# Flamingo-style gated block: the value matmuls of pair n-2 directly behind the scores of pair n

## The chip, the cores and the metric

The kernel runs on one NeuronCore of a Trainium2 chip. The metric is device microseconds of one execution; the time before is 759.59 us, the median of three runs (759.45 to 760.94). The engines are TensorE (PE in the rows; PEld is its weight load), VectorE (DVE), ScalarE (ACT), GpSimd (POOL) and SyncE (SP, which issues most loads).

## The reference

The input is x, 8 batches of 256 tokens of 128 numbers. Four sub-layers are added to it one after the other, each on a layer-normalised x and scaled by the tanh of a gate:

```python
x = x + tanh(g_xattn[0]) * L0_xattn(layernorm(x), ctx, ctx, Wq, Wk, Wv, Wo, bo, mask)   # 16 heads of 64, causal
x = x + tanh(g_ffn[0])   * L0_ffn(layernorm(x), W1, b1, W2, b2, Wr, br)                 # 8 experts, top 2
x = x + tanh(g_xattn[1]) * L1_xattn(layernorm(x), ctx, ...)                             # a small decoder layer
x = x + tanh(g_ffn[1])   * L1_ffn(layernorm(x), gate_w, w_gate, w_up, w_down)           # 8 experts, top 2
```

The change lies in the first sub-layer. There the queries come from x and the keys and values from the context; scores are scaled by 1/8, masked and causal, a softmax over 256 keys follows, then the product with the values, and the projection by Wo. Everything is float32. Products of the first projections are made from high and low parts in a rounded float32 form, three matmuls for each product.

## The kernel before, in words

The attention goes over the 8 batches in order, and in each batch over 8 pairs of heads (`hp` 0 to 7; `n = b * 8 + hp` counts pairs over all batches). The first and the last batch are written out, batches 1 to 6 are a loop on every engine. Each engine has its own instruction list, written by hand, and works it off in order; semaphores tie the lists together. No planner takes part.

A pair passes these steps, with the buffers in brackets:

- projection (`pe_proj`, L235): six matmuls give Q and K of the pair (PSUM bank `bK`); for every even pair six more (L252) give V of two pairs (`bV`). ScalarE copies them to SBUF (`act_qk` L380 to `QK`, two buffers; `act_v` L384 to `VB`).
- scores (`pe_scores`, L255): two heads by two query blocks, the causal half only, into `bS`. They wait for the QK copy and for VectorE to be done with the scores of the pair before.
- VectorE reduces each block (L516): scores with mask into `SP`, the negated maximum into `NEGM`; ScalarE takes the exponential with its row sum (L427, four blocks); VectorE takes the reciprocal (L538); GpSimd scales the rows (L558).
- transposes (`pe_transpose_probs`, L268): six, into `bT`; VectorE copies them to `PT`, one buffer for each head (`dve_probs`, L434). It makes the copies of pair n-1 behind the reciprocal of pair n.
- values (`pe_values`, L278): four matmuls of V and `PT` into `bO`. They wait for both PT copies (`pta_done`, `ptb_done`), for V, and for the copy of the previous `OT`. ScalarE copies the result to `OT` (`act_out`, L389).
- projection of OT by Wo (`pe_project`, L301), two matmuls that accumulate in `bA` over the eight pairs.

The steps of different pairs are interleaved. TensorE does in round `hp`: scores of `hp`, projection of `hp+1`, values of `hp-2`, transposes of `hp-1`, OT's projection of `hp-2` (`pe_attention`, L341). In round 7 the operands of the next batch (`pe_operands`, L310: four transposes of context and normalised x) take the place of the projection; in the last batch nothing does. The values of pair 6 of a batch come in the next batch ahead of pair 0's scores, those of pair 7 in round 1.

ScalarE does in round `hp` (`act_attention`, L398): exponentials of blocks 0 and 1, the QK copy of `hp+1` (in round 7 the copy of the operands, L396), then the exponentials of blocks 2 and 3; the OT copy of `hp-2` stands ahead of block 2 in even rounds and ahead of block 3 in odd ones, and in odd rounds the V copy follows it. VectorE (`dve_attention`, L502) does in round `hp`: the four reductions, small work that depends on the round (the tail of the batch before in rounds 2, the next operands in round 7), the reciprocal, the two PT copies of `hp-1`, and in rounds 3 to 5 statistics and the normalising of the next batch.

In the first batch TensorE has some extra waits: for the second half of the split weights in round 3, and in round 2 for the copy of `COLS`, which shares the bank `bO` with the values.

Of the kernel before, what the change touches and what calls it, by code (L numbers as in the profile page):

```python
# [22 lines left out]
PAIRS = HEADS // 2  # L23
# [23 lines left out]
def at_least(eng, sem, value):  # L47

    if isinstance(value, int) and value <= 0:
        return  # L50
    eng.wait_ge(sem, value)
# [12 lines left out]
def build(nc, x, ctx_in, mask, g_xattn, g_ffn, Wq, Wk, Wv, Wo, bo, m0_W1, m0_b1, m0_W2, m0_b2, m0_Wr, m0_br,  # L64
          w1, b1, w2, b2, g1, beta1, g2, beta2, g3, beta3, m1_gate, m1_wg, m1_wu, m1_wd, out):
    stack = ExitStack()
    with stack:
# [3 lines left out]
        def sem(name):  # L71
            return stack.enter_context(nc.semaphore(name))
# [91 lines left out]
        def s(name):  # L164
            if name not in S:
                S[name] = sem(name)
            return S[name]
# [67 lines left out]
        def pe_proj(pe, b, hp):  # L235

            n = b * PAIRS + hp
            if hp == 0:
                pe.wait_ge(s("xclo_done"), b + 1)
            at_least(pe, s("qk_done"), n)  # L240
            for side, tok in ((0, N), (1, 0)):
                cols = ds(side * INNER + hp * 128, 128)
                for k, (l, r) in enumerate(((WQKHI, XCHI), (WQKHI, XCLO), (WQKLO, XCHI))):
                    last = pe.matmul(bK[:, side * N:(side + 1) * N], l[:, cols], r[:, tok:tok + N], start=k == 0, stop=k == 2)  # L244
            last.then_inc(s("qk_ready"), 1)
            if hp % 2 == 0:
                at_least(pe, s("v_done"), b * (PAIRS // 2) + hp // 2)
                cols = ds(hp * 128, 256)
                for q in range(QB):
                    t = ds(q * T, T)  # L250
                    for k, (l, r) in enumerate(((XCHI, WVHI), (XCHI, WVLO), (XCLO, WVHI))):
                        last = pe.matmul(bV[:, q * 256:(q + 1) * 256], l[:, t], r[:, cols], start=k == 0, stop=k == 2)  # L252
                last.then_inc(s("v_ready"), 1)

        def pe_scores(pe, b, hp):  # L255

            n = b * PAIRS + hp
            pe.wait_ge(s("qk_done"), n + 1)
            at_least(pe, s("neg_done"), 4 * n)
            qk = QK[hp % 2]  # L260
            for q in range(QB):
                for h in range(2):
                    rows = slice(h * DH, (h + 1) * DH)
                    lo, w = (0, T) if q == 0 else (T, N)
                    last = pe.matmul(bS[h][:, lo:lo + w], qk[rows, q * T:(q + 1) * T], qk[rows, N:N + w], start=True, stop=True)  # L265
            last.then_inc(s("s_ready"), 1)

        def pe_transpose_probs(pe, b, hp):  # L268
            n = b * PAIRS + hp
            pe.wait_ge(s("norm_done"), n + 1)  # L270
            p = SP[hp % 2]
            for h, ready, done in ((0, "ta_ready", "pta_done"), (1, "tb_ready", "ptb_done")):
                at_least(pe, s(done), n)
                for k, c in enumerate((h * 3 * T, h * 3 * T + T, h * 3 * T + 2 * T)):
                    last = pe.transpose(bT[h][:, k * T:(k + 1) * T], p[:, c:c + T], ident[:, :])  # L275
                last.then_inc(s(ready), 1)

        def pe_values(pe, b, hp):  # L278

            n = b * PAIRS + hp  # L280
            if hp % 2 == 0:
                pe.wait_ge(s("v_done"), b * (PAIRS // 2) + hp // 2 + 1)
            pe.wait_ge(s("pta_done"), n + 1)
            pe.wait_ge(s("ptb_done"), n + 1)
            at_least(pe, s("ot_done"), n)
            for k in range(QB):
                for h in range(2):
                    v = VB[:, k, (2 * hp + h) * DH:(2 * hp + h + 1) * DH]
                    probs = PT[h][:, 0:N] if k == 0 else PT[h][:, N:N + T]
                    last = pe.matmul(bO[h * DH:(h + 1) * DH, k * T:N], v, probs, start=k == 0, stop=k == 1,  # L290
                                     skip_group_check=True)
            last.then_inc(s("ot_ready"), 1)

        def pe_uniform(pe, b):

            at_least(pe, s("tail_done"), b)
            pe.wait_ge(s("wvo_done"), 1)
            pe.wait_ge(s("cbar_done"), b + 1)
            pe.matmul(bA[:, N:N + D], CBARB[:, :], WVO[:, :], start=True, stop=True, skip_group_check=True)

        def pe_project(pe, b, hp):  # L301
            n = b * PAIRS + hp
            pe.wait_ge(s("ot_done"), n + 1)
            for q in range(QB):
                last = pe.matmul(bA[:, q * D:(q + 1) * D], OT[:, q * T:(q + 1) * T], WOS[:, hp, :], start=False,  # L305
                                 stop=hp == PAIRS - 1, skip_group_check=True)
            if hp == PAIRS - 1:
                last.then_inc(s("acc_ready"), 1)

        def pe_operands(pe, b):  # L310

            pe.wait_ge(s("xn_ready"), b + 1)
            pe.wait_ge(s("c_loaded"), 16 * (b + 1))
            at_least(pe, s("qk_done"), b * PAIRS)
            for k in range(QB):
                pe.transpose(bK[:, k * T:(k + 1) * T], CS[:, k, :], ident[:, :])
            for k in range(QB):
                last = pe.transpose(bK[:, N + k * T:N + (k + 1) * T], XN[:, k * T:(k + 1) * T], ident[:, :])
            last.then_inc(s("xct_ready"), 1)

        def pe_value_weights(pe):

            for g in range(2):
                pe.wait_ge(s("wv_loaded"), 16)
                for k in range(4):
                    c = 2 * INNER + g * 512 + k * 128
                    l = pe.transpose(bT[g][:, k * 128:(k + 1) * 128], RAW[:, c:c + 128], ident[:, :])
                l.then_inc(s("wt_ready"), 1)

        def pe_uniform_weights(pe):  # L330

            pe.wait_ge(s("wo_loaded"), 16)
            pe.wait_ge(s("wt_act"), 1)
            pe.wait_ge(s("wt_dve"), 1)
            for c in range(PAIRS):
                l = pe.matmul(bA[:, 0:D], WT[:, c * 128:(c + 1) * 128], WOS[:, c, :], start=c == 0, stop=c == PAIRS - 1)
            l.then_inc(s("wvo_ready"), 1)
            pe.wait_ge(s("rows_loaded"), 7 * 16)
            pe.transpose(bO[:, 0:128], ROWS[:, :], ident[:, :]).then_inc(s("cols_ready"), 1)

        def pe_attention(pe, b, first, final):  # L341

            pe_proj(pe, b, 0)
            if first:
                pe_value_weights(pe)
            if not first:
                pe_values(pe, b - 1, PAIRS - 2)
            for hp in range(PAIRS):
                pe_scores(pe, b, hp)
                if first and hp == 3:  # L350
                    pe.wait_ge(s("wqk_hi"), 4)
                    pe.wait_ge(s("wqk_lo"), 4)
                if hp < PAIRS - 1:
                    pe_proj(pe, b, hp + 1)
                elif not final:
                    pe_operands(pe, b + 1)
                if first and hp == 0:
                    pe_uniform_weights(pe)
                if first and hp == 2:
                    pe.wait_ge(s("cols_done"), 1)  # L360
                if hp >= 2:
                    pe_values(pe, b, hp - 2)
                elif hp == 1 and not first:
                    pe_values(pe, b - 1, PAIRS - 1)
                if hp >= 1:
                    pe_transpose_probs(pe, b, hp - 1)
                elif not first:
                    pe_transpose_probs(pe, b - 1, PAIRS - 1)
                if hp == 2:
                    pe_uniform(pe, b)  # L370
                if hp >= 2:
                    pe_project(pe, b, hp - 2)
                elif not first:
                    pe_project(pe, b - 1, PAIRS - 2 + hp)
# [1089 lines left out]
```

## Time and profile before

| | before |
|---|---|
| median of three runs | 759.59 us |
| profiled execution, own time | 759.0 us |
| its span (first to last instruction) | 757.0 us |
| PE busy | 687.4 us (91%) |
| DVE busy | 482.0 us (64%) |
| ACT busy | 336.9 us (44%) |
| POOL busy | 216.6 us (29%) |
| mean granted TensorE clock | 0.982 |

The span is what the trace shows; the own time of the profiled execution is what the runs measure, and 2 us longer. Busy time is no proof of a bound: an engine may be busy and still wait at the one place that counts, and a share is a mean over stages with different limits. The attention lies between about 20 and 329 us of the span, the first mixture of experts behind it to about 480, the decoder layer and the second mixture in the rest.

### The profile page before, as it was taken

The numbers are of one execution on the slowest core, as the hardware profiler recorded it, in microseconds if no ns is written. First come the engines' busy times: TensorE is split into PE (matmuls) and PEld (weight loads), VectorE is DVE, ScalarE is ACT, GpSimd is POOL, SyncE is SP. The second block draws the span as 40 slices with busy tenths as digits, with TensorE's granted clock in tenths as the row PEclk, the third lists the DMA queues.
The fourth block names the chain that finished last, engine by engine and source line by source line (L and its number), as shares of the span: only waits on it lengthen the run. The fifth ranks groups of instructions, "written<-read, shape, count | busy, mean of one in ns | idle before, by whom it ended". The sixth has DMA issues, their size and how long they took to land. (4 is left out here: it accounts for less than half of the span.)

```text
span 757.0 us, 15058 instructions
## 1 busy us (share of the span) xinstructions
PE 687.4 (91%) x4697; PEld 560.5 (74%) x4697; DVE 482.0 (64%) x1877; ACT 336.9 (44%) x958; POOL 216.6 (29%) x384
## 2 busy tenths in 40 slices
PE   2979999999999999979999999978898798999997
PEld 2757676767676767658888888956666587888886
DVE  2566565656565656556776767578844777576764
ACT  2656666666666666632333322256533222223221
POOL 4344434343434343410201113013454333000000
PEclk9999999999999999989999999989999799999999
DMA  8014000000000000000000001010000000000000
GB/s 226 13 44 118 18 6 16 5 18 3 20 1 20 1 14 1 16 1 1 14 15 15 14 0 43 1 57 0 2 1 1 0 1 1 15 1 14 0 16 15
DMA packets 17468, 14.49 MB, mean 19 GB/s; under 512 B 1624, under 2 KB 14480, under 8 KB 17424
## 3 DMA queue, kind: packets, MB, share of 16 engines
q1 hardware_dynamic: 14880, 12.62, 5.8%
q10 hardware_dynamic: 2544, 1.31, 0.6%
q8 instruction: 23, 0.38, 0.2%
q14 instruction: 21, 0.17, 0.1%
HBM read 12.88 MB, written 1.05 MB: 18 GB/s over the span
## 5 line engine op out<-in xcount | busy, mean ns | idle before, releaser
L427 ACT ACTIVATE ARENA<-ARENA,NEGM 128x128 f32<-128x128 f32 (+1 forms) x256 | 114.1, 447 | 101.7 <-DVE NEGM L516 101.7
L558 POOL TENSOR_SCALAR ARENA<-ARENA,RCP 128x128 f32<-128x128 f32 (+1 forms) x256 | 106.0, 433 | 177.1 <-DVE RCP L538 177.1
L848 PEld LDWEIGHTS bank<-W2S,ARENA 128*128 128x128 f32 x1024 | 123.3, 192 | 4.8
L848 PE MATMUL bank<-W2S,ARENA 128*128 128x128 f32 x1024 | 125.0, 276 | 0.0
L802 DVE SCALAR_TENSOR_TENSOR ARENA<-bank,WSL,ARENA 128x128 f32<-128x128 f32 x240 | 67.6, 344 | 49.9 <-PE bank L848 49.8
L833 PE MATMUL bank<-XTHI,SPLITS 128*128 128x512 f32 (+1 forms) x256 | 91.3, 419 | 7.8 <-DVE ARENA L750 7.8
L516 DVE CUSTOM_DVE_ANT_0 ARENA<-bank,MB 128x128 f32<-128x128 f32 (+1 forms) x256 | 75.6, 350 | 16.9 <-PE bank L265 16.6
L906 ACT ACTIVATE ARENA<-bank,COLS 128x512 f32<-128x512 f32 x64 | 44.0, 688 | 95.2 <-PE bank L833 94.9
L906 ACT ACTIVATE ARENA<-bank 128x512 f32<-128x512 f32 x64 | 38.3, 598 | 106.6 <-PE bank L833 104.9
L538 DVE RECIPROCAL RCP<-RSUM 128x4 f32<-128x4 f32 x64 | 11.4, 178 | 92.4 <-ACT ARENA L427 91.0
L244 PEld LDWEIGHTS bank<-SPLITS 128*128 128x128 f32 x384 | 49.9, 190 | 21.1 <-issue 20.8
L434 DVE COPY ARENA<-bank 128x384 f32<-128x384 f32 x128 | 63.7, 539 | 2.0 <-PE bank L275 1.9
L244 PE MATMUL bank<-SPLITS 128*128 128x256 f32 x384 | 63.1, 300 | 1.8 <-POOL SPLITS L1313 1.8
L833 PEld LDWEIGHTS bank<-XTHI,SPLITS 128*128 128x128 f32 x256 | 50.7, 198 | 18.8 <-DVE ARENA L750 8.6
L607 POOL TENSOR_TENSOR RSTD<-MV,HALF 128x4 f32<-128x4 f32 (+2 forms) x32 | 30.4, 950 | 115.8 <-DVE MV L601 115.8
L730 POOL TENSOR_TENSOR RV<-EULER,RV 128x4 f32<-128x4 f32 x8 | 8.2, 1023 | 186.5 <-DVE RV L716 186.5
L746 DVE SCALAR_TENSOR_TENSOR ARENA<-bank,COLS,ARENA 128x512 f32<-128x512 f32 x64 | 46.6, 748 | 21.0 <-ACT ARENA L906 16.6
L265 PE MATMUL bank<-ARENA 64*128 64x128 f32 (+1 forms) x512 | 59.3, 350 | 0.7
L750 DVE TENSOR_TENSOR ARENA<-bank,ARENA 128x512 f32<-128x512 f32 x64 | 43.0, 688 | 26.3 <-PE bank L833 18.9
L305 PE MATMUL bank<-WOS,ARENA 128*128 128x128 f32 x256 | 43.6, 293 | 16.2 <-ACT ARENA L389 15.5
L290 PE MATMUL bank<-ARENA 128*64 128x256 f32 (+1 forms) x512 | 55.8, 338 | 1.9 <-DVE ARENA L434 1.4
L275 PE MATMUL bank<-ident,ARENA 128*128 128x128 f32 x384 | 56.2, 283 | 0.0
(177 smaller groups left out, 1217.2 us busy)
## 6 DMA issues: line engine op xcount, KB each, us to landing
W1RAW<-in_L_ffn_W SPq DMA_DIRECT2D x8, 256.0 KB, 2.6
CS<-in_ctx SPq DMA_DIRECT2D x8, 128.0 KB, 2.8
X<-in_x ACTq DMA_DIRECT2D x4, 256.0 KB, 10.9
W1RAW<-in_L_ffn_w_gate SPq DMA_DIRECT2D x8, 128.0 KB, 2.0
W1RAW<-in_L_ffn_w_up SPq DMA_DIRECT2D x8, 128.0 KB, 2.2
out_x<-X SPq DMA_DIRECT2D x4, 256.0 KB, 2.3
RAW<-in_L_xattn_Wq SPq DMA_DIRECT2D x2, 256.0 KB, 6.5
RAW<-in_L_xattn_Wk SPq DMA_DIRECT2D x2, 256.0 KB, 7.9
```

The costliest lines, as they stand in the source:

```text
L244: last = pe.matmul(bK[:, side * N:(side + 1) * N], l[:, cols], r[:, tok:tok + N], start=k == 0, stop=k == 2)
L265: last = pe.matmul(bS[h][:, lo:lo + w], qk[rows, q * T:(q + 1) * T], qk[rows, N:N + w], start=True, stop=True)
L275: last = pe.transpose(bT[h][:, k * T:(k + 1) * T], p[:, c:c + T], ident[:, :])
L290: last = pe.matmul(bO[h * DH:(h + 1) * DH, k * T:N], v, probs, start=k == 0, stop=k == 1, skip_group_check=True)
L427: act.activation(SP[k][:, c:c + w], SP[k][:, c:c + w], ACT.Exp, bias=NEGM[k][:, i:i + 1], scale=-1.0, accum_out=RSUM[k][:, i:i + 1]).then_ ...
L434: dve.tensor_copy(PT[h][:, :], bT[h][:, 0:3 * T]).then_inc(s(done), 1)
L516: dve.tensor_tensor_reduce(out=SP[k][:, c:c + w], in0=bS[i // 2][:, q * T:q * T + w], in1=m, scale=-DH ** -0.5, scalar=HUGE, op0=ALU.add, ...
L558: last = pool.tensor_scalar(SP[k][:, c:c + w], SP[k][:, c:c + w], RCP[k][:, i:i + 1], 1.0, ALU.mult, ALU.mult)
L802: l = dve.scalar_tensor_tensor(out=ACC[:, tok], in0=y[:, tok], scalar=w, in1=ACC[:, tok], op0=ALU.mult, op1=ALU.add)
L833: l = pe.matmul(bank[:, :], l_[:, wc], r_[:, ds(c * W, W)], start=n == 0, stop=n == 2)
L848: l = pe.matmul(P[4 + e % 2][:, t * D:(t + 1) * D], HT[e % 2][:, j, t * T:(t + 1) * T], W2S[m][:, (2 * e + j) * D:(2 * e + j + 1) * D], st ...
L906: act.activation(SIL[j][:, :], P[2 * j][:, :], ACT.Silu, bias=bias).then_inc(q("sil_done"), 1)
```

## The change

In round `hp` the values of pair `hp-2` (in round 1 those of pair 7 of the batch before) are issued directly behind the scores of pair `hp`, ahead of the projection of pair `hp+1` or of the next batch's operands. The wait for `COLS` in the first batch goes with them. Transposes and OT's projection keep their places behind.

```diff
             for hp in range(PAIRS):
                 pe_scores(pe, b, hp)
+                if first and hp == 2:
+                    pe.wait_ge(s("cols_done"), 1)
+                if hp >= 2:
+                    pe_values(pe, b, hp - 2)
+                elif hp == 1 and not first:
+                    pe_values(pe, b - 1, PAIRS - 1)
                 if first and hp == 3:
                     pe.wait_ge(s("wqk_hi"), 4)
                     pe.wait_ge(s("wqk_lo"), 4)
...
                     pe_operands(pe, b + 1)
                 if first and hp == 0:
                     pe_uniform_weights(pe)
-                if first and hp == 2:
-                    pe.wait_ge(s("cols_done"), 1)
-                if hp >= 2:
-                    pe_values(pe, b, hp - 2)
-                elif hp == 1 and not first:
-                    pe_values(pe, b - 1, PAIRS - 1)
                 if hp >= 1:
                     pe_transpose_probs(pe, b, hp - 1)
```

## Rows read from the trace of the kernel before

**Rows 1.** Stretches (start:end, length, busy us of each engine (instructions), PE clock, DMA).

```profile
20.00:58.00 38.00, 32.17 (x259) 24.54 (x259) 24.66 (x126) 22.09 (x82) 16.13 (x33) 1.00 0.12 34
...
171.50:209.25 37.75, 35.70 (x288) 26.98 (x287) 23.13 (x110) 23.74 (x85) 15.75 (x35) 1.00 0.04 10
```

**Rows 2.** Waits, 20 to 340 us (who waited for whom: us, times, longest).

```profile
ACT ARENA L427 <- DVE NEGM L516: 101.7, 64, 3.4
DVE RCP L538 <- ACT ARENA L427: 91.0, 49, 2.5
...
PE bank L305 <- ACT ARENA L389: 15.5, 30, 1.7
...
ACT ARENA L389 <- PE bank L290: 4.0, 9, 2.3
```

**Rows 3.** Timeline, pair 2 of a batch (start us, duration us, instruction, [idle before]).

```profile
182.34 0.99 DVE L434 COPY ARENA<-bank 128x384 f32<-128x384 f32 x2
...
182.79 0.98 PE L244 MATMUL bank<-SPLITS 128*128 128x256 f32 x6
...
183.70 0.87 PE L290 MATMUL bank<-ARENA 128*64 128x256 f32 x8
...
184.46 0.57 ACT L380 ACTIVATE ARENA<-bank 128x512 f32<-128x512 f32 x1
...
186.30 0.53 DVE L434 COPY ARENA<-bank 128x384 f32<-128x384 f32 x1
```

**Rows 4.** Timeline, pair 7 of the last batch.

```profile
317.40 0.99 DVE L434 COPY ARENA<-bank 128x384 f32<-128x384 f32 x2
...
318.49 0.87 PE L290 MATMUL bank<-ARENA 128*64 128x256 f32 x8 [0.47 <-issue]
...
319.33 0.88 PE L275 MATMUL bank<-ident,ARENA 128*128 128x128 f32 x6
```

**Rows 5.** Timelines of PE and ACT, first projection of a batch.

```profile
171.50 0.97 PE L244 MATMUL bank<-SPLITS 128*128 128x256 f32 x6
...
172.59 0.60 ACT L380 ACTIVATE ARENA<-bank 128x512 f32<-128x512 f32 x1 [1.23 <-PE bank L244]
```

**Rows 6.** Timeline of ACT, QK copy in pair 1 and operand copy in pair 7.

```profile
180.01 0.58 ACT L380 ACTIVATE ARENA<-bank 128x512 f32<-128x512 f32 x1
...
207.35 0.57 ACT L396 ACTIVATE SPLITS<-bank 128x512 fp32r<-128x512 f32 x1
```

**Rows 7.** Timeline of PE, the operands in pair 7.

```profile
205.78 0.44 PE L316 MATMUL bank<-ident,CS 128*128 128x128 f32 x2
206.05 0.38 PE L318 MATMUL bank<-ident,XN 128*128 128x128 f32 x2
```

**Rows 8.** Timeline of DVE, PT copies in pairs 1, 4, 5, 6, 7 and the next 0.

```profile
177.86 1.02 DVE L434 COPY ARENA<-bank 128x384 f32<-128x384 f32 x2
...
191.40 0.99 DVE L434 COPY ARENA<-bank 128x384 f32<-128x384 f32 x2
...
195.76 0.99 DVE L434 COPY ARENA<-bank 128x384 f32<-128x384 f32 x2
...
201.17 0.99 DVE L434 COPY ARENA<-bank 128x384 f32<-128x384 f32 x2
...
205.23 0.99 DVE L434 COPY ARENA<-bank 128x384 f32<-128x384 f32 x2
...
209.20 0.99 DVE L434 COPY ARENA<-bank 128x384 f32<-128x384 f32 x2
```

**Rows 9.** Timeline of DVE, PT copies of the first batch, pairs 2, 3, 4, 7.

```profile
28.02 0.99 DVE L434 COPY ARENA<-bank 128x384 f32<-128x384 f32 x2
...
31.99 0.99 DVE L434 COPY ARENA<-bank 128x384 f32<-128x384 f32 x2
...
36.56 0.99 DVE L434 COPY ARENA<-bank 128x384 f32<-128x384 f32 x2
...
54.42 0.99 DVE L434 COPY ARENA<-bank 128x384 f32<-128x384 f32 x2
```

## The prediction

> **What bounds the kernel now.** The edit lies in the attention, so the view by stretches of time comes first, cut at the batches. One batch of the loop takes 37.75 us, TensorE is busy 35.70 us of it, no other engine over 24 [rows 1]. That looks like a stage bound by TensorE, with 2 us a batch to gain. The sums of waits, read second, say more: ScalarE waits for VectorE's maxima (101.7 us in all), VectorE for ScalarE's exponentials (91.0 us), and TensorE in 30 places for the copy of OT (15.5 us) [rows 2]. Engines that wait for each other in turn form a ring, so I read the timeline of one pair third.
>
> In pair 2, VectorE starts its two PT copies (pair 0's probabilities) at 182.34 and ends them at 183.33; the reduction of pair 2's scores follows, then ScalarE's first two exponentials, its copy of the next projection (QK) at 184.46, the other two exponentials, and the reciprocal, behind which the next PT copies start at 186.30 [rows 3]. From PT copies to PT copies is the ring; it took 3.96 us here. TensorE feeds it twice: with the scores, which are early, and with the projection of pair n+1, which is early too. It starts at 182.79, straight behind the scores, and ScalarE takes it only at 184.46.
>
> The values of pair n-2 read those same PT copies. They stand at 183.70, 0.37 us behind the copies' end [rows 3]. So the projection is now the work that covers the time TensorE would spend waiting for PT. That is the fact on which the forecast turns.
>
> **The change part by part.** It moves four matmuls (eight records) of values from behind the projection to ahead of it, in pairs 1 to 7, and nothing else. No instruction is added or removed, no DMA is moved on any queue, and the work of VectorE, ScalarE, GpSimd and SyncE keeps its order. TensorE works in order, so behind the waiting values stand the projection, the transposes and OT's projection; ScalarE's QK copy waits for the first of these, and behind it in ScalarE's queue stand two exponentials, on which VectorE's reciprocal waits.
>
> *Where the values can start.* In pair 2 the scores are issued by 182.79 and the PT copies end at 183.33, so TensorE must stand for over half a microsecond. What a wait of this kind costs is in the trace: in pair 7 of the last batch there is no projection, so the values already stand directly behind the scores. There the PT copies start at 317.40, the values at 318.49, the next group at 319.33 [rows 4]: values 1.09 us after the start of the copies, the next work 0.84 later. Bounds for the first term: 0.99 (the two copies themselves) and, as far above, 1.19; I take 1.09 because it is this very sequence.
>
> *From projection to QK copy.* Where ScalarE really waits for a projection, it starts to copy 1.09 us after the first of the six matmuls (171.50 to 172.59) [rows 5]. The lower bound is their 0.97 us of busy time; I take 1.09.
>
> So the QK copy can start at 1.09 + 0.84 + 1.09 = 3.02 us after the start of the PT copies. Now it starts 2.12 us after (182.34 to 184.46). The next ring step ends a fixed tail later: 1.84 us after the QK copy in even pairs (184.46 to 186.30), 2.33 in odd ones, where ScalarE also copies V (180.01 to 182.34) [rows 3, 6]. The new ring is 4.86 us in an even and 5.35 in an odd pair, where the old one was not longer already. In pair 7 ScalarE copies the next batch's operands in place of QK. Those four transposes run from 205.78 to 206.43 [rows 7]; with the 0.12 us that the projection's copy comes after its matmuls' end (1.09 - 0.97) that is 0.77, so the copy is at 1.09 + 0.84 + 0.77 = 2.70, not 2.12 (205.23 to 207.35) [rows 6, 8], and the ring is 2.70 + 1.85 = 4.55.
>
> *Pair by pair*, with the starts of the PT copies [rows 3, 8], before and after: pair 1, 4.48 to 5.35 (+0.87); pair 2, 3.96 to 4.86 (+0.90); pair 3, 5.10 to 5.35 (+0.25); pair 4, 4.36 to 4.86 (+0.50); pair 5, 5.41, where VectorE's own extra work is longer, so nothing; pair 6, 4.06 to 4.86 (+0.80); pair 7, 3.97 to 4.55 (+0.58). That is 3.90 us a batch, and 23.4 for the six of the loop. Pair 0 is not touched, and the delay passes through it: OT's projection of pair 5, ahead of the batch's first projection, waits for the ScalarE queue that is late.
>
> First batch: pair 1 has no values to move. Pair 2 takes 3.97 now (28.02 to 31.99) and pair 3 4.57, so +0.89 and +0.78. Pairs 4 to 6 take 17.86 us together, 5.95 each, for VectorE's statistics of the other chunks, so nothing; pair 7 +0.58 [rows 9]. Sum 2.25. Last batch: as the others without pair 7, whose order doesn't change: 3.32. Total 23.4 + 2.25 + 3.32 = 29.0 us.
>
> *What costs nothing.* In the first batch the wait for the COLS copy moves ahead of a projection. VectorE makes that copy before it reduces pair 1's scores, which pair 2's scores wait for anyway. V's copy, the transposes and OT's projection come later in TensorE's queue, but TensorE has 35.70 / 8 = 4.5 us of work a pair [rows 1] and gets round inside a ring of 4.86 or 5.35. GpSimd's scaling gets more time before the transposes. What goes: the waits for OT (15.5 us), since by then OT has long had its values. They vanish from TensorE and give nothing back, because the ring sets the time and not TensorE.
>
> *Clock.* TensorE would be busy 35.7 of some 41.65 us, 86%. In the first batch it was busy 32.17 of 38 us, 85%, with single waits of 1.7 us, and the granted clock was 1.00, the 2.4 GHz level [rows 1, 2]. So I add nothing. The Trainium skill (TensorE: Matmul & The Clock Gate, Part 1: The HAM clock gate) says that the throttled state is the default and activity releases it, so a change that makes TensorE idle could cost clock as well; by that rule the time would be above my sum, and the stretch at 85% speaks against it here.
>
> The profiled execution took 759.0 us for a span of 757.0, and the median of the runs is 759.59; they differ by 0.6. 759.0 + 29.0 = 788.0, by the median 788.6. Forecast: 788.3 us.
>
> **The rivals.**
> *Faster: OT sooner.* TensorE's one visible wait is for OT, OT needs the values, the values would come 0.9 us sooner (182.79 against 183.70) [rows 3]. If that ended the wait, 15.5 us would go: 744. For it speaks that TensorE is the busiest engine. Against it: ScalarE waited for the values in only 9 places, 4.0 us [rows 2]; OT is late because of its place in ScalarE's queue. It decides if the PT copies are done before the scores end. Chance 4%.
> *No change.* The wait for PT merely takes the place of the wait for OT, and the QK copy has enough slack. The projection now ends (182.79 + 1.09 = 183.88) 0.58 us before it is taken at 184.46 [rows 3]; if the values started at once, that slack would hold most of their 0.84. It needs the stall to be absent: 759.5. Chance 4%.
> *Less, by TensorE's account.* TensorE stands some 0.6 us for PT in seven pairs, 4.2 us a batch or about 32 in all, and is given back the 15.5 for OT: +16, 775. It is right if part of the ring's lateness is caught up where VectorE has slack. Against it: in pairs 1, 2, 6 and 7 the ring has no slack to catch up with. Chance 14%.
> *More: the clock falls.* If the granted clock went to its lower level for one batch, TensorE's 35.7 us would be at most 71, some 30 more than the new batch: up to 818; a part of a batch costs a part. Chance 5%.
>
> **How the numbers follow.** The forecast case has 73%. Its own range: some 44 steps grow, so 0.1 us on a step's first term is 4.4 us, and with both terms at their lower bounds (0.10 + 0.12) it is 779; 0.2 us more than taken gives 797. The range reaches down to 772 to hold the case by TensorE's account, and up to 800. Without the faster and the equal case, most of the clock's and the ends, that leaves out under 2 in 10. What a measurement of this kernel tells from no change is about 0.2%, 1.5 us; so faster 4%, same 4%, slower 92%.
>
> **What would show it.** Right: values start about 1.1 us after the PT copies in every pair, with a TensorE wait ended by VectorE's copy of line 434; ScalarE's QK copy ended by TensorE in nearly all pairs; hardly a wait of OT's projection; ring steps of 4.86 and 5.35; a loop batch of 41.65 us; the stages behind the attention unchanged in length. Wrong: values starting at the end of the scores, a batch under 39 us, or a clock below 1.00 in the loop.

## The result, and the profile after

The changed kernel takes 787.35 us (median of four runs, 786.52 to 788.45) against 759.52 us before: a ratio of 1.0381 with a 95% interval of 1.0344 to 1.0418, so 3.8% slower. A second set of six runs, taken beside experiments, gave 787.02 us. The forecast was 788.3 us in a range of 772 to 800. The profiled execution took 787.53 us, its span is 785.3 us, 28.3 more than before.

The view by stretches of time, one loop batch of the changed kernel, answers to [rows 1]:

```profile
185.49:227.10 41.61, 35.33 (x288) 27.64 (x287) 23.00 (x110) 24.35 (x85) 15.84 (x35) 1.00 0.03 9
```

A batch takes 41.6 us where it took 37.75. TensorE's busy time has not grown (35.33 against 35.70), and the granted clock is 1.00 as before. So the added time is made of waits, on every engine. The sums of waits between 20 and 370 us answer to [rows 2]:

```profile
DVE RCP L538 <- ACT ARENA L427: 120.5, 56, 3.1
ACT ARENA L427 <- DVE NEGM L516: 99.3, 64, 3.4
ACT ARENA L380 <- PE bank L244: 34.4, 45, 1.3
...
PE bank L290 <- DVE ARENA L434: 27.5, 33, 1.4
...
PE bank L305 <- ACT ARENA L389: 12.2, 24, 1.2
...
PE bank L290 <- issue: 10.7, 23, 0.5
...
ACT ARENA L389 <- PE bank L290: 4.0, 9, 2.3
```

Two waits have grown from next to nothing. The values (L290) wait for VectorE's PT copies (L434), 27.5 us in 33 places, against 1.4 us in 2 places before; in another 23 places, 10.7 us, the view puts the same stall down to "issue": in rounds 3, 5 and 7 the values, too, start just behind the end of the PT copies. ScalarE's QK copy (L380) waits for the projection (L244), 34.4 us in 45 places, against 8.4 us in 7. The first shows on the busiest engine, the second on one that is busy 43% of the time; the experiments below tell which of them the time is made of. VectorE's reciprocal waits longer for the exponentials (120.5 against 91.0 us), since these stand behind the QK copy.

The timeline of pair 2 of that batch answers to [rows 3] (start, duration, instruction, idle time before it and its releaser):

```profile
196.74 0.93 PE L265 MATMUL bank<-ARENA 64*128 64x128 f32 x8
...
197.14 0.99 DVE L434 COPY ARENA<-bank 128x384 f32<-128x384 f32 x2
...
198.39 0.87 PE L290 MATMUL bank<-ARENA 128*64 128x256 f32 x8 [0.72 <-DVE ARENA L434]
...
199.19 0.98 PE L244 MATMUL bank<-SPLITS 128*128 128x256 f32 x6
...
200.21 0.60 ACT L380 ACTIVATE ARENA<-bank 128x512 f32<-128x512 f32 x1 [0.84 <-PE bank L244]
...
200.70 0.38 ACT L389 ACTIVATE ARENA<-bank 128x256 f32<-128x256 f32 x1
...
202.07 0.99 DVE L434 COPY ARENA<-bank 128x384 f32<-128x384 f32 x2
```

Read it as a chain: PT copies at 197.14, values at 198.39, projection at 199.19, QK copy at 200.21, the next PT copies at 202.07. Each start is set by the one before it, the last by way of two exponentials and the reciprocal. The ring takes 4.93 us here, and took 3.96.

### The profile page after: what moved, and what is told of

The parts are those of the page before. It is cut to its first block and busy times, and to the rows that moved or that the text cites. A ratio compares the mean times of both kernels' runs of the same rounds, so it can differ in the third digit from the quotient of the medians.

```text
span 785.3 us, 15058 instructions
## 1 busy us (share of the span) xinstructions
PE 683.8 (87%) x4697; PEld 564.0 (72%) x4697; DVE 480.9 (61%) x1877; ACT 341.4 (43%) x958; POOL 217.4 (28%) x384
## 5 line engine op out<-in xcount | busy, mean ns | idle before, releaser
L290 PE MATMUL bank<-ARENA 128*64 128x256 f32 (+1 forms) x512 | 55.7, 335 | 38.2 <-DVE ARENA L434 27.5
L538 DVE RECIPROCAL RCP<-RSUM 128x4 f32<-128x4 f32 x64 | 11.4, 178 | 121.4 <-ACT ARENA L427 120.5
L290 PEld LDWEIGHTS bank<-ARENA 128*64 128x64 f32 x512 | 35.9, 136 | 66.2 <-DVE ARENA L434 30.5
L244 PE MATMUL bank<-SPLITS 128*128 128x256 f32 x384 | 63.2, 301 | 1.8 <-POOL SPLITS L1313 1.8
L434 DVE COPY ARENA<-bank 128x384 f32<-128x384 f32 x128 | 63.6, 539 | 1.1 <-PE bank L275 1.1
L244 PEld LDWEIGHTS bank<-SPLITS 128*128 128x128 f32 x384 | 49.9, 190 | 13.5 <-issue 13.2
L746 DVE SCALAR_TENSOR_TENSOR ARENA<-bank,COLS,ARENA 128x512 f32<-128x512 f32 x64 | 46.6, 748 | 21.0 <-ACT ARENA L906 17.5
L305 PE MATMUL bank<-WOS,ARENA 128*128 128x128 f32 x256 | 44.8, 297 | 13.8 <-ACT ARENA L389 12.2
```

What stands on the lines that cost most here:

```text
L434: dve.tensor_copy(PT[h][:, :], bT[h][:, 0:3 * T]).then_inc(s(done), 1)
L746: l = dve.scalar_tensor_tensor(out=HT[e % 2][:, j, :], in0=P[2 * j + 1][:, :], scalar=COLS[:, e * 4 + 2 + j:e * 4 + 3 + j], in1=SIL[j][:, ...
```

## The experiments

In all of them, lines below the edit are shifted by a few, so the PT copies, for example, stand in line 442 of one kernel and 439 of another. Comments in the diffs are notes for the reader, and `...` stands for lines left out.

**Only the wait ahead of the projection** (`e1_waits_only`). The order of before, with TensorE's wait for both PT copies added behind the scores, in rounds 1 to 7:

```diff
                 pe_scores(pe, b, hp)
+                if hp >= 2 or not first:
+                    if hp >= 1:
+                        pe_values_waits(pe, b, hp - 2)   # pta_done and ptb_done of that pair
```

> The order of before, with one thing added: TensorE waits for both PT copies directly behind the scores, ahead of the projection; the values stay behind the projection. TensorE stands as long as in the changed kernel, but only the wait, not the value matmuls, is ahead of the projection. Ring theory (the late QK copy costs the time): the QK copy can start 1.1 to 1.25 + 1.02 = 2.1 to 2.3 us after the PT copies start, as in the kernel before (2.12 to 2.15); the values, now behind a late projection, make the OT copy late by 0.3 to 0.65 us in rounds 1, 2 and 6. Some 1.7 us a batch: 768 to 776 us. Rival by TensorE's account (each stall of TensorE costs its own length): the same stalls, so the same time as the changed kernel, 785 to 789. Rival (only the value matmuls in front cost): 759 to 761.

Measured: 767.77 us against 757.97 before in the same set, ratio 1.0130 (1.0104 to 1.0155). The timeline of pair 2:

```profile
188.07 0.99 DVE L442 COPY ARENA<-bank 128x384 f32<-128x384 f32 x2
...
189.16 0.94 PE L244 MATMUL bank<-SPLITS 128*128 128x256 f32 x6 [0.51 <-DVE ARENA L442]
...
190.03 0.87 PE L295 MATMUL bank<-ARENA 128*64 128x256 f32 x8
...
190.19 0.57 ACT L388 ACTIVATE ARENA<-bank 128x512 f32<-128x512 f32 x1
...
190.95 0.38 ACT L397 ACTIVATE ARENA<-bank 128x256 f32<-128x256 f32 x1 [0.18 <-PE bank L295]
...
192.34 0.99 DVE L442 COPY ARENA<-bank 128x384 f32<-128x384 f32 x2
```

TensorE stands for the PT copies as in the changed kernel (0.51 us here, 0.72 there), yet the QK copy starts 2.12 us after them (188.07 to 190.19), exactly as before, and has no wait ahead of it. The ring is 4.27 us; the OT copy, which now waits for its values, makes most of the 0.31 over 3.96. It shows best in pair 1:

```profile
182.95 1.02 DVE L442 COPY ARENA<-bank 128x384 f32<-128x384 f32 x2
...
186.59 0.38 ACT L397 ACTIVATE ARENA<-bank 128x256 f32<-128x256 f32 x1 [0.52 <-PE bank L295]
```

The OT copy starts 3.64 us after the PT copies where it took 3.01 (177.86 to 180.87), and the step grows as much, from 4.48 to 5.12 us. The total is 0.2 us under what the ring theory gave and far from both rivals, so the stall itself is not the price. With it alone 9.8 us are lost, with the value matmuls between the stall and the projection 27.8 (787.35 - 759.52). The 9.8 are no part of the 27.8: in the changed kernel the OT copy waits for its values no more than before (4.0 us in 9 places, in both).

**V behind the values** (`e2_v_behind_values`). Even rounds as before; in odd rounds the values come between the QK and the V part of the projection:

```diff
                 if hp < PAIRS - 1:
                     pe_proj(pe, b, hp + 1)        # now Q and K only
...
                 elif hp == 1 and not first:
                     pe_values(pe, b - 1, PAIRS - 1)
+                if hp < PAIRS - 1:
+                    pe_proj_v(pe, b, hp + 1)
```

> The order of before, but in odd rounds the six V matmuls stand behind the values: scores, QK projection, values, V projection, transposes. Even rounds are as before. Ring theory: the QK copy is as early as before, V has about a microsecond to spare, the OT copy no longer waits for the values in round 3: 757 to 760 us. Rival (values that come sooner, or a V that comes later, cost by themselves): the odd rounds lose what they lost in the changed kernel, about 0.8 + 0.2 + 0.5 us a batch: 768 to 772.

Measured: 758.34 us, ratio 1.0001 (0.9987 to 1.0016). Moving the values ahead of V costs nothing that can be measured: of the two things that a projection feeds, V has time to spare. That QK has not is read from the changed kernel, whose QK copy waits 0.84 us in pair 2.

**PT copies ahead of the reciprocal, old and new order** (`e3_copies_first_old_order`, `e4_copies_first_new_order`). The same edit on VectorE, once on the kernel before and once on the changed one:

```diff
+                if hp >= 1:
+                    dve_probs(dve, b, hp - 1)
+                elif not first:
+                    dve_probs(dve, b - 1, PAIRS - 1)
                 dve.wait_ge(s("exp_done"), 4 * (n + 1))
                 dve.reciprocal(RCP[k][:, :], RSUM[k][:, :]).then_inc(s("recip_done"), 1)
-                if hp >= 1:
-                    dve_probs(dve, b, hp - 1)
-                elif not first:
-                    dve_probs(dve, b - 1, PAIRS - 1)
```

> TensorE's order of before; VectorE makes the two PT copies of pair n-1 ahead of the reciprocal of pair n, in the time in which it waits for the exponentials. Ring theory: the copies (0.99 us) leave the ring, which is then shorter than TensorE's work of 4.5 us a pair; TensorE bounds the attention at 35.7 to 36.3 us a batch: 744 to 750 us. Rival (the exponentials, not the copies, set the ring, and the copies delay the reciprocal): 759 to 765.

> As the kernel with the copies ahead of the reciprocal, but TensorE's order of the changed kernel, values directly behind the scores. Ring theory: PT is there when the scores end, so the values don't wait; the QK copy comes about 0.35 us later than ScalarE could take it, which costs up to 0.4 us in even rounds: 748 to 760 us, at most 12 above the kernel with the same copies and the old order. Rival (the order itself costs on TensorE: changes of format, waits, clock): 28 us above that kernel, 772 or more.

Measured: with the old order 738.64 us, ratio 0.9747 (0.9722 to 0.9771); with the new one 746.60 us, ratio 0.9851 (0.9825 to 0.9877). The first is faster than either kernel of this case, and faster than I expected; the second lies just under its range. One batch of the first, and its sums of waits:

```profile
162.17:197.59 35.42, 34.72 (x288) 26.93 (x287) 24.00 (x109) 23.87 (x85) 15.96 (x35) 1.00 0.03 11
```

```profile
DVE ARENA L434 <- PE bank L275: 41.6, 40, 1.6
DVE ARENA L516 <- PE bank L265: 35.3, 46, 2.3
...
DVE RCP L542 <- ACT ARENA L427: 4.3, 9, 1.1
```

VectorE now waits for TensorE where it waited for ScalarE: the wait of the reciprocal for the exponentials has gone from 91.0 us [rows 2] to 4.3. The copies fill it, the ring is shorter than TensorE's work, and TensorE is busy 98% of a batch (34.72 of 35.42). My 744 to 750 took TensorE's busy time of before, 35.70, as its floor; 34.72 is less. Why stays open. Having fewer waits is not the reason by itself: in the kernel with the wait alone TensorE stands over 4 us of a batch for PT, and its busy time there is 34.69 (188.07 to 226.96).

With the new order on top, pair 2 reads:

```profile
175.24 0.93 PE L265 MATMUL bank<-ARENA 64*128 64x128 f32 x8
...
176.10 0.87 PE L290 MATMUL bank<-ARENA 128*64 128x256 f32 x8
...
177.92 0.60 ACT L380 ACTIVATE ARENA<-bank 128x512 f32<-128x512 f32 x1 [0.24 <-PE bank L244]
```

The values follow 0.86 us behind the scores without a wait, and the QK copy is late by 0.24 us only. The same change to TensorE's order that costs 27.8 us with PT late costs 8.0 (746.60 - 738.64) with PT early. Of these 8.0 us, 5.0 show as TensorE's wait for OT, whose copy stands behind the late QK copy (10.7 us against 5.7 in the kernel with the old order); the rest is not accounted for.

**Odd or even rounds alone** (`e5_odd_rounds_only`, `e6_even_rounds_only`). The change, with `early = hp % 2 == 1` (or `== 0`) choosing the place of the values:

```diff
+                early = hp % 2 == 1
-                if hp >= 2:
+                if early and hp >= 2:
                     pe_values(pe, b, hp - 2)
...
+                if not early and hp >= 2:
+                    pe_values(pe, b, hp - 2)          # behind the projection, as before
```

> The values are moved only in odd rounds (1, 3, 5, 7). Ring theory: each round pays its own lateness of the QK or operand copy, as the steps of the changed kernel show: 0.81 + 0.17 + 0.01 + 0.49 = 1.5 us a batch, 11 in all: 767 to 771 us. Rival by TensorE's account (each stall costs its length: 1.09 + 3 x 0.47 = 2.5 us in the odd rounds, 3 x 0.72 = 2.2 in the even ones): more than half of the 28, 772 to 775.

> The values are moved only in even rounds (2, 4, 6). Ring theory: 0.97 + 0.56 + 0.86 = 2.4 us a batch, some 17.5 in all: 773 to 778 us, more than the odd rounds cost. Rival by TensorE's account: less than half of the 28, 769 to 772.

Measured: odd rounds 770.18 us, ratio 1.0159 (1.0126 to 1.0191), 10.6 above the 759.57 of that set; even rounds 772.32 us, ratio 1.0180 (1.0148 to 1.0212), 12.8 above. The odd rounds came as expected. The even ones cost less than the ring steps added up to, and the result is 0.7 us under the range of the theory and 0.3 over that of its rival, so by itself it decides nothing. The PT copies of pairs 1 to 4 in the kernel with even rounds alone say why:

```profile
186.17 1.02 DVE L439 COPY ARENA<-bank 128x384 f32<-128x384 f32 x2
190.65 0.99 DVE L439 COPY ARENA<-bank 128x384 f32<-128x384 f32 x2
...
195.57 0.99 DVE L439 COPY ARENA<-bank 128x384 f32<-128x384 f32 x2
200.16 0.99 DVE L439 COPY ARENA<-bank 128x384 f32<-128x384 f32 x2
```

Pair 2 takes 4.92 us as in the changed kernel, and pair 3 takes 4.59, though nothing was moved in it and it took 5.10 before [rows 3, 8]. Half a microsecond of pair 2's loss is given back in pair 3, where TensorE had been late and now has time to catch up. The scores of pair 3 show it, first in the kernel before, then in this one:

```profile
186.52 0.93 PE L265 MATMUL bank<-ARENA 64*128 64x128 f32 x8
```

```profile
195.27 0.93 PE L265 MATMUL bank<-ARENA 64*128 64x128 f32 x8
```

Before, they started 0.22 us after the PT copies (186.30); here they start 0.30 ahead of them (195.57). The first batch has nothing to give back, since its pair 3 took 4.57 us already [rows 9]. Some 0.51 us in seven batches is 3.6 us, most of the 4.7 by which I was too high (17.5 - 12.8), and of the 4.1 by which the two halves (23.4) fall short of the 27.5 that the whole change costs in the same set (787.02 - 759.57).

**Without the values' wait for V** (`e7_no_v_wait`), with the changed kernel beside it:

```diff
-            if hp % 2 == 0:
-                pe.wait_ge(s("v_done"), b * (PAIRS // 2) + hp // 2 + 1)
             pe.wait_ge(s("pta_done"), n + 1)
```

> The changed kernel without the wait of the values for V in even pairs (the wait for PT covers it, since V is copied earlier in ScalarE's queue). In the changed kernel the values start 1.25 us after the PT copies in even rounds, which have this wait, and 1.09 in odd ones, which don't. Theory: the extra wait costs 0.15 us in a stall, on the ring, in three rounds a batch: about 3 us less than the changed kernel, 783 to 785. Rival (even and odd rounds differ for another reason): no change, 786 to 788.

> The changed kernel once more, as a reference beside the three others on the same chip: 785 to 788 us by every theory.

Measured: 784.84 us (783.59 to 786.66), ratio 1.0352 (1.0326 to 1.0378); the changed kernel beside it 787.02 us (785.71 to 788.77). Pair 2:

```profile
195.62 0.99 DVE L432 COPY ARENA<-bank 128x384 f32<-128x384 f32 x2
...
196.71 0.87 PE L288 MATMUL bank<-ARENA 128*64 128x256 f32 x8 [0.57 <-DVE ARENA L432]
...
200.39 0.99 DVE L432 COPY ARENA<-bank 128x384 f32<-128x384 f32 x2
```

The values start 1.09 us behind the PT copies where they took 1.25, and the ring is 4.77 instead of 4.93. The total is 2.2 us less, where I expected 3; the single runs of the two kernels overlap a little, the rows do not.

## Why the prediction was right, and where it was not

**The place of the loss: right.** The values start at the end of the PT copies in rounds 1 to 7, the QK copy waits for TensorE, and the kernels above speak against the alternatives: a stall without values in front leaves the QK copy where it was (9.8 us from the late OT copy), and values in front of V alone cost nothing. With PT early the order costs 8.0 us instead of 27.8.

**The ring steps: right in sum.** The PT copies of a batch of the changed kernel, which answer to [rows 8] (pairs 7, the next 0, 1, 4, 5, 6 and 7; pairs 2 and 3 stand above):

```profile
180.98 0.99 DVE L434 COPY ARENA<-bank 128x384 f32<-128x384 f32 x2
...
185.44 0.99 DVE L434 COPY ARENA<-bank 128x384 f32<-128x384 f32 x2
...
191.85 1.02 DVE L434 COPY ARENA<-bank 128x384 f32<-128x384 f32 x2
...
207.34 0.99 DVE L434 COPY ARENA<-bank 128x384 f32<-128x384 f32 x2
...
212.26 0.99 DVE L434 COPY ARENA<-bank 128x384 f32<-128x384 f32 x2
...
217.68 0.99 DVE L434 COPY ARENA<-bank 128x384 f32<-128x384 f32 x2
...
222.60 0.99 DVE L434 COPY ARENA<-bank 128x384 f32<-128x384 f32 x2
```

| pair | before | predicted | measured |
|---|---|---|---|
| 1 | 4.48 | 5.35 | 5.29 |
| 2 | 3.96 | 4.86 | 4.93 |
| 3 | 5.10 | 5.35 | 5.27 |
| 4 | 4.36 | 4.86 | 4.92 |
| 5 | 5.41 | 5.41 | 5.42 |
| 6 | 4.06 | 4.86 | 4.92 |
| 7 | 3.97 | 4.55 | 4.46 |

The sum of the gains is 3.87 us a batch against 3.90 predicted. Pair 0 kept its 6.41 us (185.44 to 191.85). The first batch lost 2.03 us from its pair 2 to the end of pair 7 (28.31 to 60.71 against 28.02 to 58.39), against 2.25. The last batch came out as forecast by luck. Its pair 5, which the prediction left alone as in the other batches, took 4.58 us before and takes 5.27; the step behind its pair 7 is 0.74 us shorter than before (3.40 against 4.14), and it is as short in the kernel with V behind the values (3.41), so this is not the change's doing. Behind the attention nothing changed by more than half a microsecond: the first matmul of the mixture came 28.7 us later (358.44 against 329.72), and the span ended 28.3 later.

**The terms of a step: each somewhat off, and by luck the errors cancel.** The first term was taken as 1.09 us in every pair. It is 1.09 to 1.12 in odd rounds, and 1.25 in even ones, outside the bounds that I gave (0.99 to 1.19): the row that it was read from [rows 4] is of an odd round, whose values don't wait for V. The second, 0.84, is 0.80, and the third, 1.09, is 1.02. The row for that [rows 5] is of a batch's first projection, which takes 1.09 in the changed kernel as well (185.49 to 186.58). The V matmuls behind it are not the reason, as odd rounds have them too and take 1.02 (193.77 to 194.79); the reason stays open. 1.25 + 0.80 + 1.02 = 3.07 in even rounds and 1.09 + 0.80 + 1.02 = 2.91 in odd ones stand around the 3.02 that I used.

**"They vanish": wrong.** I wrote that TensorE's waits for OT go altogether. They went from 15.5 us to 12.2 [rows 2]. OT's values are early, but ScalarE copies OT behind the QK copy, and that is what is late: in the timeline of pair 2 the value matmuls end at 199.26 and the OT copy starts at 200.70, straight behind the QK copy. The Trainium skill (TensorE: Matmul & The Clock Gate, Architectural detail: the array is 16× 32×32, not 1× 128×128) calls ScalarE's queue strict FIFO; the trace agrees, with these 1.44 us. The step had no weight in the sum, since the ring sets the time either way.

**Pair by pair as separate losses: wrong in detail.** The sum treats each pair's gain as its own. The kernel with even rounds alone shows that pair 2 gives 0.51 us back in pair 3 when pair 3 is left as it was. In the full change that slack is used up by pair 3's own move (5.27 us), so the total was right; the prediction had not worked this out.

**The clock: as taken.** TensorE is busy 85% of a batch with waits of up to 1.4 us, and the granted clock of the loop is 1.00, the 2.4 GHz level. The rule of the Trainium skill (TensorE: Matmul & The Clock Gate, Part 1: The HAM clock gate) that idleness throttles did not bite at these gaps.

**The rivals.** By TensorE's account (775) stalls cost their length, and the waits for OT are given back. In the kernel with the wait alone TensorE stands 31.5 us for PT (21.2 and 5.3 ahead of the projection, 5.0 ahead of the operands), and its waits for OT fall by 13.4 to 2.1; by that account 18 us would be lost, and 9.8 were. The case of no change needed the stall to be absent, and it was there. The faster case needed PT to be there before the scores end; where it is, in the kernel with the copies first, values directly behind the scores still lose, by 8.0 us.

## What to carry to other kernels

Before moving work on the busiest engine, look for what the work that it passes was hiding: a block that follows a wait for the end of a ring belongs behind whatever feeds the ring's next step, however little its own length seems to matter. Find a ring by two engines that wait for each other in turn, and measure one turn from an instruction to its next instance; a gain lies in taking links out of it, as the PT copies ahead of the reciprocal did (738.64 us, 2.5% under the kernel before), and a busy share of 95% on another engine does not show that such a gain is missing.

## What the runs showed of the hardware that was not expected

A wait that has long been met still costs time when it stands with one that has not. With the wait for V among the others, the values of pair 2 started 1.25 us after the PT copies began, without it 1.09: 0.16 us in each even round of the loop, and 2.2 us in the total. In the kernel before the same wait stood behind a projection, where there was time for it: from the projection to the values it took 0.91 us (182.79 to 183.70), and as much in a round without that wait (188.28 to 189.19 in round 3 of the kernel with V behind the values).
